# Second copy of the attention keys: by a DMA from ScalarE's queue instead of by a ScalarE operation

**Profile.** One profiled execution on the slowest core, in us unless ns is written; L12 is line 12 of the kernel. 1 busy time (PEld: TensorE's weight loads), 2 busy tenths in 40 slices (PEclk: granted clock), 3 DMA queues, 4 the chain that ended last, 5 costly groups with the idle time before them and its releaser, 6 DMA issues.

```text
span 693.8 us, 18119 instructions; the slowest of 8 cores (692.3 to 693.8 us)
## 1 busy us (share of the span) xinstructions
PE 581.7 (84%) x3849; PEld 462.9 (67%) x3849; DVE 638.6 (92%) x5433; ACT 531.9 (77%) x2260; POOL 325.2 (47%) x646
## 2 busy tenths in 40 slices
PE   3466656899996689999668999888999999999996
PEld 2343434676664467666446766677899999999985
DVE  2899999999999999999999999978799899999866
ACT  2798888888887788888778888745777887887852
POOL 1444454777754367775536767407134224225001
PEclk9555555555555555555555555579999999999999
DMA  4122212000000000000000000041435545455310
GB/s 111 33 77 76 64 28 67 2 2 1 2 1 3 1 2 2 2 3 2 1 2 2 3 0 2 2 103 24 102 78 120 109 94 123 89 117 114 91 32 17
DMA packets 18061, 29.58 MB, mean 43 GB/s; under 512 B 1824, under 2 KB 5792, under 8 KB 17952
## 3 DMA queue, kind: packets, MB, share of 16 engines
q1 hardware_dynamic: 17952, 28.41, 18.2%
HBM read 27.88 MB, written 0.52 MB: 41 GB/s over the span
## 4 chain that ended last, share of the span: by engine, by line
DVE 55%; PE 36%; POOL 3%; issue 3%; ACT 2%; DMA 0%; POOLq 0%; DVEq 0%; ACTq 0%
DVE terms L1073 10%; DVE terms L1040 9%; DVE bank L1050 8%; PE bank L1687 8%; DVE k_scores L1065 7%; PE bank L1706 7%; DVE terms L1053 6%; DVE terms L1060 5%; PE bank L1356 5%; DVE coeffs L1078 4%; PE bank L1469 2%; PE bank L1720 2%; PE bank L1719 2%; PE bank L1520 2%; PE bank L1449 1%
## 5 line engine op out<-in xcount | busy, mean ns | idle before, releaser
L1449 PE MATMUL bank<-base_scores,raw 32*32 32x31 f32 (+15 forms) x896 | 131.1, 230 | 81.6 <-DVE raw L1060 67.0
L1449 PEld LDWEIGHTS bank<-base_scores,raw 32*32 32x32 f32 x896 | 79.2, 135 | 153.9 <-DVE raw L1060 134.7
L762 ACT ACTIVATE bank<-k_scores,shift 32x32 f32<-32x32 f32 x448 | 140.1, 313 | 48.8 <-DVE k_scores L1065 34.0
L771 ACT ACTIVATE k_scores<-bank,coeffs 32x31 f32<-32x31 f32 (+1 forms) x448 | 121.8, 272 | 18.2 <-PE bank L1449 8.3
L1073 DVE CUSTOM_DVE_ANT_0 terms<-k_scores,bank 32x32 f32<-32x32 f32 x446 | 113.5, 255 | 2.6 <-ACT k_scores L771 1.1
L1065 DVE SCALAR_TENSOR_TENSOR k_scores<-bank,score,shift 32x1 f32<-32x1 f32 x447 | 91.0, 204 | 0.0
L1040 DVE CUSTOM_DVE_ANT_0 terms<-k_scores,bank 32x32 f32<-32x32 f32 x447 | 88.8, 199 | 0.0
L1053 DVE CUSTOM_DVE_ANT_0 terms<-k_scores,bank 32x32 f32<-32x32 f32 x447 | 80.2, 179 | 0.0
L1060 DVE CUSTOM_DVE_ANT_0 terms<-coeffs,bank 32x32 f32<-32x32 f32 x448 | 76.4, 170 | 0.0
L1050 DVE RECIPROCAL bank<-bank 32x1 f32<-32x1 f32 x448 | 73.2, 163 | 1.4 <-ACT bank L762 1.2
L502 POOL TENSOR_TENSOR vm<-vm 128x256 f32<-128x256 f32 (+1 forms) x32 | 19.0, 594 | 115.5 <-DVE vm L1177 114.3
(11 more groups left out here) (267 smaller groups left out, 1726.6 us busy)
## 6 DMA issues: line engine op xcount, KB each, us to landing
gate_ring<-gates_dram SPq DMA_DIRECT2D x28, 512.0 KB, 7.1
wraw<-in_wsplit SPq DMA_DIRECT2D x21, 256.0 KB, 2.7
wo<-in_wo SPq DMA_DIRECT2D x16, 256.0 KB, 8.0
gate_ring<-gates_dram SPq DMA_DIRECT2D x4, 384.0 KB, 6.7
gate_ring<-gates_dram SPq DMA_DIRECT2D x4, 128.0 KB, 5.3
rows<-in_rows SPq DMA_DIRECT2D x1, 320.0 KB, 5.1
xs<-in_x SPq DMA_DIRECT2D x1, 256.0 KB, 3.1
w<-in_w SPq DMA_DIRECT2D x1, 256.0 KB, 5.4
```

The lines of the kernel that those rows point to most:

```text
L762: nc.scalar.activation(by_slot(e_row[n % 2]), row(m, u), ACT.Exp, bias=shift[:, n % 2:n % 2 + 1], scale=-1.0, accum_out=z_row[n % 2]).then ...
L771: nc.scalar.activation(key_block(m)[:, u, after(u):], column_bank[:, 0:ROWS - after(u)], ACT.Identity, scale=coeffs[:, m % 2, 1, c:c + 1]) ...
L1449: nc.tensor.matmul(column_bank[:, 0:ROWS - after(u)], raw[:, n % 4, 0:1].to_broadcast([KEYS, KEYS]), base_scores[:, m % 2, after(u):ROWS], ...
```

**Timings so far.**

- time, median of 3 runs: 695.79 us (695.68 to 696.35)
- profiled execution's own time: 695.57 us
- its span, slowest core: 693.8 us
- busy over the span: PE 84%, DVE 92%, ACT 77%, POOL 47%
- busy from 530 to 540 us: PE 10.00, DVE 9.64, ACT 7.68 us; granted clock 1.00
- busy from 540 to 550 us: PE 9.90, DVE 9.17, ACT 9.69 us; granted clock 1.00
- copy of the keys (`kh`): ACT, 16 of 64x512, 617 ns median
- issue to landing: `ident` 64 KB 2.7 us (start); `gate_ring` 512 KB 7.1 us; `wo` 256 KB 8.0 us
- PE's weight loads waited for ACT's probs, 467 to 670 us: 6.9 us in 10 waits

**Computes.**

```python
# per head h; S = 512 tokens, D = 128, P = 64
q = rope(x @ Wq[h]); k = rope(x @ Wk[h])
v = sum_e gv[:, h, e] * (x @ Wv[h, e])        # gv: the 2 chosen of 8 experts
att = softmax(q @ k.T / sqrt(64))
out += sum_e (att @ v) * go[:, h, e] @ Wo[h, e]
```

**Change tried.** From pair 1 on, `kh` is written by a DMA that ScalarE issues, at the start of its slots 7 and 1, ahead of the slot's other operations, once the cast to `sk` has ended. Pair 0's two copies stay operations. Each head has its own semaphore for the landing.

```diff
-                if m < 2:
-                    act.wait_ge(s["kh_cleared"], 1)
+                act.wait_ge(s["kh_cleared"], 1)
                 nc.scalar.copy(kh[qa, head, :], sk[ka, head, :].bitcast(F32)).then_inc(s["kh_ready"], 1)
+
+            def keys_by_dma(n, head):
+
+                qa, ka = halves[head], halves[1 - head]
+                act.wait_ge(s["qk_high"], 2 * n + head + 1)
+                act.dma_start(kh[qa, head, :].bitcast(F32), sk[ka, head, :].bitcast(F32)).then_inc(s[f"kh_moved_{head}"], 16)
 
             def slots(b, hp, begin, end, first, side, ending=False):
 
                 base = b * (PAIRS * UNITS) + hp * UNITS
                 for t in range(begin, end):
+                    if t == T_HEAD1 + 1 and not first:
+                        keys_by_dma(b * PAIRS + hp, 1)
+                    if t == T_HEAD0 + 1 and not ending:
+                        keys_by_dma(b * PAIRS + hp + 1, 0)
                     i = t - MOVED_AFTER
...
                     if t == T_HEAD1 and not first:
                         high_parts(b * PAIRS + hp, 1)
-                    if t == T_HEAD1 + 1 and not first:
-                        keys_again(b * PAIRS + hp, 1)
                     if t == T_HEAD0 and not ending:
                         high_parts(b * PAIRS + hp + 1, 0)
-                    if t == T_HEAD0 + 1 and not ending:
-                        keys_again(b * PAIRS + hp + 1, 0)
...
                         if st == 0:
-                            pe.wait_ge(s["kh_ready"], 2 * pair + head + 1)
+                            if pair:
+                                pe.wait_ge(s[f"kh_moved_{head}"], 16 * pair)
+                            else:
+                                pe.wait_ge(s["kh_ready"], head + 1)
                             pe.wait_ge(s["qk_low"], 2 * pair + head + 1)
```

More of the change, by code:

```diff
@@ L272, in build @@
             x2_ready x2_transposed xtn_ready logits e_gate e_held xhi_ready xlo_ready
-            v_mm qk_mm vm_ready v_ready qk_ready qk_transposed qk_high kh_cleared kh_ready qk_low
+            v_mm qk_mm vm_ready v_ready qk_ready qk_transposed qk_high kh_cleared kh_ready kh_moved_0 kh_moved_1 qk_low
             s_mm s_max s_exp p_transposed pT_ready o_mm o_ready o_turned u_ready uT_sb uT_low wo_split sum_inverted y_mm yT_ready z_transposed
```

**Effect.** New time over old: 1.0093, so slower.

The kernel with the change took 702.42 us (median of 4 runs, 701.63 to 702.60) against 695.73 us before on the same chip: a ratio of 1.0093, 95% interval 1.0081 to 1.0106, so 6 to 7 us slower. Its profiled execution has a span of 700.6 us, against 693.8 us.

What follows compares the result with a forecast made beforehand. The prediction took TensorE to bound the kernel where the change acts; 4.2 us for seven slots 7 plus 0.3 us for the last pair's slot 1 made 4.5 us, so 700.2 us, range 697.8 to 702.8 us.

Steps and rivals of the forecast that it cites:

- removing the copy gives nothing: Slot 7, steady pairs: the 0.62 us key copy starts behind the operation TensorE waits for, so removing it gives nothing.
- the issue lies in the critical run: ScalarE's slot 7: the issue delays what TensorE waits for, about 0.6 us in each of seven slots, 4.2 us.
- the issue in slot 1 is hidden except in the last pair: Slot 1: ScalarE regains the copy's time and TensorE has slack; only the last pair's shorter slots cost 0.3 us.
- the transfer is hidden: Keys' DMA: issued by 540.1, wanted at 544.0 or 0.6 us later; 64 KB had landed in 2.7 us.
- seven slots taken as equal: Slot 7 of seven pairs: each was said to grow by about 0.6 us, 4.2 us together.
- a late landing: Keys' DMA behind loads of gates (7.1 us) and output weights (8.0 us): may add up to 2 us a pair.
- The rival with its price: Slot 7: issue holds ScalarE under 0.1 us, time stays at 696.0 us; chance 0.11 for within 0.2%.

**Why the prediction came out a little low.**

**The main cause of the 6 to 7 us.** ScalarE needs 0.47 us to issue a DMA and 0.57 us in all until its next operation starts, and the change puts this ahead of the operations for which TensorE, the bound of this stage, waits once a pair. Pairs grew from 25.08 to 25.65 us; seven times this is 4.0 us, and the last pair adds 0.3. With the copies kept and only such issues added, the kernel took 701.4 us with pairs of 25.65 us; with the same 14 DMAs issued by SyncE it took 696.3 us with pairs of 25.08 us, the same as before the change. The second part, 2 to 3 us, is TensorE's clock, which fell on several cores behind the first of these waits: with the first pause filled by matmuls that nobody reads the changed kernel took 699.8 instead of 702.4 us (1.0056 instead of 1.0093 times the kernel before).

**Right: removing the copy gives nothing.** The prediction said that the 0.62 us copy stands behind the last operation that TensorE waits for. With neither copy nor issue on ScalarE the ratio to before was 1.0002.

**Right: the issue lies in the critical run, 0.6 us a slot, seven times.** Measured 25.65 - 25.08 = 0.57 us on every core. The estimate of 0.5 to 0.6 us, from SyncE's issues (0.59 us), was a little high for the issue itself (0.47 us), but about 0.1 us passes before the next operation starts. One detail differs: the prediction named ScalarE's output scaling as what TensorE waits for, and with the change TensorE stands idle already for the exponential ahead of it, about 0.45 us.

**Right: the issue in slot 1 is hidden except in the last pair, 0.3 us.** TensorE's slots after slot 7 kept their 3.3 us. From the last pair's cast of head 0 to the end, the undisturbed cores took 55.4 us with the change, 55.1 us with the copies kept and issues in slot 7 alone, and 54.5 to 54.6 us before: the first step is slot 1, 0.3 us, the second slot 7. It is hidden because ScalarE has the copy's time back: with the copy kept in slot 7 of pair 0 and the issue in slot 1 that first pair was 0.34 us longer.

**Right: the transfer is hidden.** Landing took 2.2 to 8.6 us over all cores, and TensorE waited for it once on one core, 0.5 us. The prediction had leaned on a load of 64 KB that landed in 2.7 us; the transfer is 128 KB, with a median of 4.5 us on the slowest core, so the margin was thinner than it made it. The Trainium skill, "DMA: Bandwidth & Descriptors", section "Issuing engines are not separate DMA queues", says that issuing from several engines only saves the issuing sequencer's time, "which is usually small relative to the DMA itself". The rows agree in size, 0.47 us of issue against a landing of 4.5 us; but the small part is the one on the critical path here, and the large one is not.

**The step that failed: seven slots taken as equal.** The prediction multiplied one steady slot by seven. Six behave so: TensorE's idle time in them is about 0.45 us, and its clock stayed at 2.4 GHz on all cores from 504 to 640 us. In the first, TensorE had a pause before the change already, and it grew from 1.10 to 1.71 us; after that the granted clock fell from 2.4 to 1.2 GHz on five of eight cores. A single issue added at that place alone cost 2.6 us of kernel time. The prediction's sum, which has no term for this, gives what cores with an undisturbed clock show: from the cast of pair 1's first keys to the end 209.3 and 209.4 us against 204.9 to 205.1 us before, about 4.3 us for the predicted 4.5. The time is that of the slowest core, so a fall of 1.6 us on four cores and 2.9 us on one goes into it. That 702.4 us still lies in the stated range of 697.8 to 702.8 us is luck as far as this part goes: nothing in the prediction stood for the clock, and what it held ready beyond 4.5 us was a late landing, which did not come. The Trainium skill, "TensorE: Matmul & The Clock Gate", section "What's actually happening", knows just these two levels, set by how busy the engine has been; the transposes of 0.66 and 1.12 us and the filled pause agree. Before the change one core had already fallen there (0.86 in the rows from 488 to 500 us), which was a sign that could have been read.

**The rival with its price.** The prediction's other way was an issue that holds ScalarE for under 0.1 us and leaves the time at 696.0 us. The issue took 0.47 us, so that way was closed.

**What to carry to other kernels.**

An asynchronous copy is not free on the engine that issues it: here the issue and its wait took 0.57 us where the copy cost 0.52 to 0.62, and its place in the queue decides, not its size. Put it on a queue that is idle (SyncE's cost nothing here), or behind the last operation that somebody waits for (no run tried this with the issue; the old copy stood there and cost nothing); and before taking an operation off an engine, check that a stall of the bound engine ends behind it. When a kernel waits a little longer, look at the granted clock core by core behind each pause that grows: half a microsecond more of waiting cost up to 3.2 us there, and the slowest core sets the time.

**What the runs showed of the hardware that was not expected.**

- The clock's fall came in two sizes. Between 488 and 500 us a fallen core showed 0.86 (1.6 us lost) or 0.72 (2.9 to 3.2 us lost), in four different kernels. The cores do the same work, and what decides is not shown. One thing goes with it: with the pause of 1.7 us, the clock fell on 12 of the 15 cores that had a granted clock below 1.00 between 460 and 464 us as well, at the end of the scan, and on 1 of the 9 that had 1.00 there. With the pause of 1.1 us it was 1 of 11 and 0 of 13.
- A low clock where TensorE isn't the bound costs nothing that can be seen. In the kernel before, core 3 had a mean clock of 0.68 over its whole span, at half rate through the scan, and reached pair 0 at 464.8 us; the others came there between 464.2 and 466.4 us.
- SyncE's issue of the same transfer took 0.50 us (median), ScalarE's 0.47 us, while SyncE's loads of gates and weights took about 0.6 us in the same stage.
